# Sorted mixture-of-experts blocks: both transpositions as plain identity matmuls in two column halves

**Trace summary.** One profiled execution on the slowest core, in us unless ns is written; L12 is line 12 of the kernel. 1 busy time (PEld: TensorE's weight loads), 2 busy tenths in 40 slices (PEclk: granted clock), 3 DMA queues, 4 the chain that ended last, 5 costly groups with the idle time before them and its releaser, 6 DMA issues. The chain is left out here.

```text
span 2480.7 us, 38639 instructions
## 1 busy us (share of the span) xinstructions
PE 2083.1 (84%) x10920; PEld 1044.9 (42%) x10920; DVE 1455.7 (59%) x3131; ACT 1330.8 (54%) x2445; POOL 1017.9 (41%) x1050
## 2 busy tenths in 40 slices
PE   8878456673999990599999989999889999649996
PEld 3432233342333330255555533333277888513332
DVE  6762578986444440266666634444368788617888
ACT  6650343342555550377777745555456666437885
POOL 3330321221766667211111177777356666302222
PEclk9988787685999995699999999999899999869998
DMA  6654433334444541455555424454001111123332
GB/s 199 211 141 106 105 96 84 93 89 123 106 112 114 124 111 39 110 141 140 138 140 141 128 58 91 91 109 104 21 23 38 38 37 37 38 61 98 113 109 71
DMA packets 171119, 243.56 MB, mean 98 GB/s; under 512 B 55907, under 2 KB 141892, under 8 KB 167812
## 3 DMA queue, kind: packets, MB, share of 16 engines
q1 hardware_dynamic: 148100, 209.66, 32.8%
q0 software_dynamic: 22912, 32.61, 5.2%
HBM read 157.91 MB, written 77.82 MB: 95 GB/s over the span
## 5 line engine op out<-in xcount | busy, mean ns | idle before, releaser
L1241 ACT ACTIVATE hidden<-hidden_psum,b 128x896 f32<-128x896 f32 x384 | 365.9, 1003 | 302.9 <-PE hidden_psum L1113 301.5
L1113 PE MATMUL hidden_psum<-tokens,w 64*128 64x448 f32 x1536 | 344.5, 568 | 29.6 <-PEq L841 29.2
L1295 DVE SCALAR_TENSOR_TENSOR weighted<-y_psum,b,w_bc 128x448 f32<-128x448 f32 x192 | 131.2, 683 | 386.9 <-PE y_psum L1128 386.9
L169 PE MATMUL ln_xc<-X,centre 128*128 128x448 f32 (+1 forms) x448 | 238.4, 618 | 114.1 <-DVE X L695 95.1
L1128 PE MATMUL y_psum<-hidden,w 128*64 128x448 f32 x1536 | 331.8, 554 | 0.0
L1254 ACT ACTIVATE hidden<-hidden_psum,block_weights 128x256 f32<-128x256 f32 x560 | 219.7, 474 | 178.4 <-PE hidden_psum L1177 178.3
L1026 POOL DMA_INDIRECT scr_sorted<-moved_rows,position x256 | 252.8, 988 | 77.6 <-issue 73.1
L1044 POOL DMA_INDIRECT moved_rows<-scr_sorted_out,position x256 | 248.3, 970 | 79.9 <-issue 77.7
L209 ACT ACTIVATE ln_r<-ln_var,eps 128x448 f32<-128x448 f32 x224 | 142.1, 634 | 248.3 <-PE ln_var L194 125.9
L1113 PEld LDWEIGHTS hidden_psum<-tokens,w 64*128 64x128 f32 x1536 | 133.6, 188 | 212.9 <-issue 107.9
L1036 POOL DMA_DIRECT2D scr_sorted_out<-block_rows_out x140 | 75.5, 539 | 345.2 <-DVE block_rows_out L1327 339.0
(11 more groups left out here) (200 smaller groups left out, 3436.3 us busy)
## 6 DMA issues: line engine op xcount, KB each, us to landing
w_bc<-scr_wtok SPq DMA_DIRECT2D x48, 896.0 KB
block_weights<-in_pair_w SPq DMA_DIRECT2D x140, 258.5 KB, 2.8
scr_xn<-xn SPq DMA_DIRECT2D x80, 224.0 KB, 1.9
tokens_plus_y<-scr_xn SPq DMA_DIRECT2D x56, 224.0 KB, 2.7
out<-out_tile SPq DMA_DIRECT2D x56, 224.0 KB, 2.4
X<-in_x SPq DMA_DIRECT2D x6, 1792.0 KB, 9.0
scr_sorted<-zero SPq DMA_DIRECT2D x56, 165.0 KB, 3.5
block_rows<-scr_sorted SPq DMA_DIRECT2D x140, 66.0 KB, 2.5
```

The lines of the kernel that those rows point to most:

```text
L169: pe.matmul(self.xc[:, b, 0:TW], CEN[:], x, start=True, stop=True).then_inc(self.centred, 1)
L1113: mm = pe.matmul(hp[:, s % 2, a, 0:TW], w1[rows_of, s * P:(s + 1) * P], S[rows_of, b, :], start=True, stop=True)
L1241: act.activation(hs[:, k % (2 * CH0)], hp[:, k % 2, :, 0:TW], ACT.Gelu, bias=b1[:, e, c:c + 1])\
```

**Old kernel.**

| what | value |
|---|---|
| time, median of 3 | 2487.89 us (2479.85 to 2490.38) |
| profiled execution: time, span | 2482.88 us, 2480.7 us |
| PE busy over the span | 2083.1 us (84%) |
| DVE busy | 1455.7 us (59%) |
| ACT busy | 1330.8 us (54%) |
| granted TensorE clock, mean | 0.909 |

**Computes.**

```python
def _L0_ffn_ref(x, Wg, bg, W1, b1, W2, b2):   # D = 64, H = 256, E = 8
    xf = x.reshape(-1, D)
    gate_logits = xf @ Wg + bg
    top_w, top_i = jax.lax.top_k(gate_logits, 2)
    top_w = jax.nn.softmax(top_w, axis=-1)
    w_dense = jnp.sum(jax.nn.one_hot(top_i, E) * top_w[..., None], axis=1)
    out = jnp.zeros_like(xf)
    for e in range(E):
        h = jax.nn.gelu(xf @ W1[e] + b1[e], approximate=False)
        out = out + w_dense[:, e:e + 1] * (h @ W2[e] + b2[e])
    return out.reshape(B, L, D)

t = t + _L0_ffn_ref(_ln_t(t), ...)
x = _from_tokens(t, x)
x = x + _L1_conv_ref(_ln_c(x), ...)           # and a second mixture after it
```

**Patch.** Both transpositions were transpose instructions, one for each 128 tokens. They become plain matmuls with the identity as the moving operand and 64 columns of the data as weights, each written to one half of the output partitions. The tokens of the second 128 rows of a block therefore land in partitions 64 to 127 of PSUM rather than in columns 128 to 255, and the copy into both halves of `block_tokens` becomes four copies of 64x128 instead of two of 64x256. The waits on `xs_done` count four in place of two.

```diff
-            xt_psum = wps[0:C, 1, 0:BT]
+            xt_psum = wps[:, 1, 0:P]
...
-                        wait(pe, xs_done, 2 * n)
+                        wait(pe, xs_done, 4 * n)
...
                     def turn_tokens(n, m):
                         for s in range(2):
-                            tr = pe.transpose(xt_psum[:, P * s:P * s + P], tkb[:, m % 4, s, 0:C], ident[:])
+                            tr = pe.matmul(xt_psum[C * s:C * s + C], tkb[:, m % 4, s, 0:C], ident[:], start=True, stop=True)
                         tr.then_inc(turn, 1)
...
-                            pe.wait_ge(xs_done, 2 * n + 2)
+                            pe.wait_ge(xs_done, 4 * n + 4)
...
                         for s in range(2):
-                            tr = pe.transpose(back_psum(s), ys[:, m % 2, P * s:P * s + P], ident[:])
+                            for j in range(2):
+                                at = P * s + C * j
+                                tr = pe.matmul(back_psum(s)[C * j:C * j + C], ys[:, m % 2, at:at + C], ident[:],
+                                               start=True, stop=True)
                         tr.then_inc(back, 1)
...
-                        for h in range(2):
-                            dve.tensor_copy(xs[C * h:C * h + C, m % 2], xt_psum).then_inc(xs_done, 1)
+                        for s in range(2):
+                            for h in range(2):
+                                dve.tensor_copy(xs[C * h:C * h + C, m % 2, P * s:P * s + P], xt_psum[C * s:C * s + C])\
+                                    .then_inc(xs_done, 1)
```

**Effect.** Run time went up by 2.3%.

The changed kernel took 2543.01 us (median of 4, 2539.85 to 2546.86) against 2485.66 us before: ratio 1.0233, 95% interval 1.0205 to 1.0261. It is slower by 57 us, or 0.41 us for each of the 140 blocks. The profiled execution spans 2542.2 us.

What follows compares the result with a forecast made beforehand. The prediction took the loop of token turn, four narrower copies and up products to bound each block: up products start at 1.95 to 2.15 instead of 1.80 us, likeliest +0.17 us x 140 = +24 us, giving 2511 us, between 2493 and 2532.

Steps and rivals of the forecast that it cites:

- What bounds the stretch: In the 140 sorted blocks: token turn, copies and up products close every block, which then takes 3.02 to 3.2 us.
- the 0.23 us between the end of the last copy and the start of the up products: Copies end at 1.57 us, up products start at 1.80: at most 0.23 us spare, about 0.1 us for the signal.
- its four parts: One block before takes 2.87 us on TensorE: token transposition 0.34, down products 1.02, output transposition 0.44, up products 1.07.
- The cost of a narrow copy: Token copies on VectorE: a 128-wide one costs 0.28 to 0.33 us, four cost 1.1 to 1.3 us.
- The likeliest value: Each of 140 blocks gets 0.17 us longer, +24 us in all; chance of a slower kernel 0.72.
- TensorE's own share: TensorE alone moves by -0.1 to +0.2 us a block: output turn adds some 0.2, one tiling may give back time.
- The two joints: Between token turn, down products and output turn: one tiling through all may give back up to 0.1 us at each.
- The way to the other side: Narrow copies cost only about 0.22 us each, column halves run undrained: block 2.77 us, kernel about 2474 us; chance faster 0.10.

**Why the prediction was wrong.**

The main cause of the measured +57 us is the copy of the tokens out of PSUM on VectorE. It grew from two copies of 64x256 (0.85 us) to four of 64x128 (1.24 us), on a chain that already set the time of every block: token transposition, copies, the up products that wait for them, and the next token transposition behind these. With those narrow copies put alone into the kernel before, it took 2535.01 us (+51 of the 57 us). With the changed kernel's token transposition issued ahead of the up products, so that the same four copies no longer hold up the up products, it took 2469.81 us, 14 us under the kernel before.

- **What bounds the stretch: the mechanism was right, its size too small.** The prediction forecast a slower kernel, because the loop of token transposition, copies and up products closes every block. That is what happened. It put the block at 3.02 to 3.2 us and the kernel at 2511 us, with 2532 as the upper bound; measured were 3.29 us and 2543 us.
- **The step that failed: the 0.23 us between the end of the last copy and the start of the up products.** The prediction took it for a gap with up to 0.23 us to spare and allowed about 0.1 us for the signal. In the blocks shown before, after, and with the output transposition alone changed, the same 0.23 us stands there, also where TensorE had been idle for 0.48 us; on average over the blocks after the change it is 0.25. Nothing was spare. That is 0.13 us x 140 = 18 us too little. With 0.23 in place of 0.1 the prediction's own terms give 3.12 to 3.32 us a block, and the measured 3.29 lies inside. The signal alone was not underrated: a TensorE instruction that waits for the copies starts 0.04 us after the last one ends. In the other 0.18 us TensorE's instruction stream goes through two register operations for the next waits, which the prediction did not count. Where the weight load itself was the first instruction behind the wait, in the run with the token transposition issued earlier, it started 0.05 us after the copy's end.
- **The bound of the kernel before.** Its profile showed TensorE busy 59.92 of 60 us, and the prediction took its four parts (0.34, 1.02, 0.44, 1.07 us) as its own pace. Leaving out one of the two wide copies made the kernel before 9.7 us faster, with the output transposition followed by the up products after 0.37 instead of 0.44 us. The wait was hidden under the modelled end of the output transposition. The Trainium skill (Perfetto Trace Analysis, Tensor Engine Instruction) says that a matmul's end is estimated from its size rather than observed; the 0.07 us here agree with it.
- **The cost of a narrow copy: right.** Between 0.28 and 0.33 us each was forecast; 0.31 us from one to the next was measured (1.24 for four), with a duration of 285 ns against 414 ns at twice the width. By the Trainium skill (VectorE: DVE Perf Modes, The TRN2 errata) a PSUM-to-SBUF operation pays 120 cycles and one for each element, at 0.96 GHz. As an estimate from that page, this gives 258 and 392 ns; the measured ones, which decide, are longer by 22 to 27 ns. That a fixed part is paid for each instruction agrees: twice the width costs 1.45 times as much.
- **The likeliest value within its own terms.** They gave the up products a start 0.15 to 0.35 us later, and the sum went on with 0.17, near the low end, without a reason. That value, 3.04 us a block, holds 1.15 us for the four copies; 1.24 was measured. With the measured terms, 0.04 (the first copy starts later after the transposition) + 0.39 (copies) = 0.43 us x 140 = 60 us, against 57 measured. Of the 0.25 us by which 3.04 fell short of 3.29, 0.13 are the way from copy to up products, 0.09 the copies and 0.04 the later start (rounded).
- **TensorE's own share: right in its bounds.** A move of -0.1 to +0.2 us a block was forecast. With the copies cut down in both kernels, a block took 2.74 us with the change and 2.78 without, and the whole kernels 2468.41 and 2474.77 us. The output transposition takes 0.54 instead of 0.37 us, close to the forecast 0.2 more. The two joints, for which up to 0.1 us each was allowed, give back more than it costs: token transposition to down products 0.27 instead of 0.34, down products to output transposition 0.86 instead of 1.01. The Trainium skill (TensorEngine Tiling (Array Packing), Key Properties) says that a change of the tiling mode drains TensorE; the second joint, 128*64 to 128*128 before and one tiling after, agrees in part. It took 0.91 us with the output transposition alone changed and 0.96 us with the token transposition alone changed, so 0.10 of its 0.15 us go with the output transposition's tiling and 0.05 with the token transposition. The first joint was 128*64 on both sides before too, so its 0.07 us isn't shown to be that rule.
- **The way to the other side.** The prediction's case for a faster kernel was copies of about 0.22 us each and a TensorE block of 2.77 us. The TensorE half came true (2.74 us); the copies did not. Copies of 0.22 us would not have been enough either: with the measured 0.76, 0.23 and 1.06 us the chain is 2.93 us, above the 2.87 of before.

What stays open: of the 57 us, the narrow copies alone show 51. The remaining 6 fit two terms that differ between the two traces, averaged over some 100 blocks: the first copy starts 0.74 instead of 0.70 us after the token transposition, and the four copies take 1.24 instead of 1.22 us. Together this is about 0.05 us x 140 = 7 us. But the two intervals (1.0188 to 1.0222 and 1.0205 to 1.0261) overlap, and no run isolates either term, or tells the plain matmuls from the place where they land.

**What to carry to other kernels.**

When an instruction's output is laid out anew, price the reader of the output first: cutting two PSUM copies into four of half the width cost 0.36 us a block here (51 us in 140 blocks), more than the 0.04 us that TensorE won. Follow the loop from producer over copy and signal back to the producer, and call the time between a release and the start it releases spare only where a run with a shorter chain leaves that start where it was. Look also at what stands between the wait and the instruction that needs it: here a second wait on the same count, and the register operations that work out the counts of the waits behind the first, lie on the loop. Taking the second wait out was not run, so what it would give isn't shown. If the loop binds, moving the producer one stage earlier in the software pipeline turned 2543 us into 2470 us with the same work.

**What was unexpected of the hardware.**

- From the end of a VectorE copy to the start of the TensorE product that waits for it 0.23 us pass in the blocks shown of three profiles (0.28 us in the block shown of the kernel before with narrow copies), over a fourth of the wide copies' 0.85 us. Only 0.04 us of it is the signal. In the rest TensorE's instruction stream goes through register operations that work out the counts of the waits behind it, about 0.09 us from one to the next. Where none stood in between, the weight load followed the copy after 0.05 us.
- A TensorE shown as busy for 59.92 of 60 us (the kernel before) was held back by VectorE's copies. A matmul's modelled end covered a wait of 0.07 us a block.
- Two plain matmuls of 64 outputs, side by side in the column halves, turn the tokens in a shorter time to the next group (0.27 us, four instructions) than two transpose instructions did (0.34 us).
